# First mixture of a two-layer language-model tower: inner units weighed before the second product, second weights held stationary

## The chip, the cores and the metric

The kernel runs on one core of one Trainium2 chip. The metric is the device time of one execution in microseconds; smaller is better. Engines are named as the profile names them: PE is TensorE, with PEld its weight loads, DVE is VectorE, ACT is ScalarE, POOL is GpSimd, SP issues DMAs.

## The reference

16 sequences of 128 tokens with 64 channels (2048 rows of 64) pass a token embedding, a landmark attention, then a block with rotary attention and a mixture of 8 experts, then a second layer with attention and a mixture of 6 experts. The change is about the first mixture:

```python
flat = _rmsnorm(x, ln2_w).reshape(-1, Cx)
probs = jax.nn.softmax(flat @ router_w.T, axis=-1)
tp, ti = jax.lax.top_k(probs, TOPK)                      # TOPK = 2
tp = tp / (jnp.sum(tp, axis=-1, keepdims=True) + 1e-09)
weights = jnp.sum(tp[..., None] * jax.nn.one_hot(ti, NE, dtype=flat.dtype), axis=1)
out = jnp.zeros_like(flat)
for e in range(NE):                                      # NE = 8
    hh = jax.nn.silu(flat @ w1[e].T) * (flat @ w3[e].T)  # 170 inner units
    out = out + weights[:, e:e + 1] * (hh @ w2[e].T)
return x + out.reshape(Bx, Tx, Cx)
```

Every expert is computed for every token; the routing weight is zero for all but two. The second mixture has the same form with 6 experts of 64 units in three pairs, biases and a small router network.

## The kernel before, in words

The 16 sequences are worked in four groups (q or g, 0 to 3) of four blocks of 128 tokens, 512 tokens a group. The program is a list of steps, `ORDER`. Every engine walks the same list and issues its own part of each step, so the list fixes the order in every queue; semaphores carry the dependences. The list comes from two tables of slots (`FIRST` for the steps up to the first router, `SECOND` for the second layer) and spacings per group. Names of steps: F4a and F4e split the normed rows into a high and a low part and transpose them, F4b makes the router's logits, R0 is the first router (21 small operations of VectorE on one batch of two groups, `ROUTER_OPS`), M0 is one chunk of the first mixture, A1 and A2 are the second layer's attention, M1 its norm and router logits, R1 its router, L1 to L3 its expert products, W the weighing of an expert pair, Z the last sum and the store.

The 8 experts' 170 inner units are cut in 11 chunks of 128 or fewer rows a group (`CHUNKS`): "f" is the first 128 units of one expert, "r" holds the last 42 of three experts (two in the last). There are 44 chunks in all. One chunk (step M0) is: two first products of 512 tokens (`u1` and `u3`, weights split in high and low part, two matmuls each, into two banks that alternate between chunks), the SiLU of u1 on ScalarE into `gate`, the product of u3 and gate on VectorE into `hid` (L1186). Two chunks behind (`LAG0`) follow the second products of TensorE, function `part`: for each of the four blocks the 128x128 piece of `hid` is stationary and 64 or 128 columns of w2 move, tokens come out in the partitions, and two experts fill a bank ("pair"). VectorE weighs a finished pair with the routing weights (`weigh`, L1092, 128x512), GpSimd adds the pairs (L628), VectorE folds the two halves and adds the residual (`finish`). A pair of the profile's records stands for one such matmul in float32.

Other places that the text names: L801 is the SiLU, L1249 every matmul of the helper `mm`, L1046 and L1082 operations of the router, L1163 the residual after the attention's projection, L1006 a norm's centring, L1244 the last addition. GpSimd also makes each norm's inverse root (`inverse_root`, L585 and L593).

## Time and profile before

| | us |
|---|---|
| median of 3 runs (lowest, highest) | 305.17 (303.48, 307.44) |
| the profiled execution | 305.29 |
| its span, first to last instruction | 303.5 |
| TensorE busy in the span | 250.9 |
| TensorE weight loads busy | 185.4 |
| VectorE busy | 170.2 |
| ScalarE busy | 109.9 |
| GpSimd busy | 78.1 |

The profiled execution is one run of the program with the hardware profiler; times in the rows are from its first instruction. Busy time is the union of an engine's instructions. Matmuls are pipelined: a record lasts longer than the array is held, so the distance from one start to the next is what a product costs in a row of them. Instructions of one form that follow one another are merged into one row with their count.

### The profile page before, as it was taken

The numbers are of one execution on the slowest core, as the hardware profiler recorded it, in microseconds if no ns is written. First come the engines' busy times: TensorE is split into PE (matmuls) and PEld (weight loads), VectorE is DVE, ScalarE is ACT, GpSimd is POOL, SyncE is SP. The second block draws the span as 40 slices with busy tenths as digits, with TensorE's granted clock in tenths as the row PEclk, the third lists the DMA queues.
The fourth block names the chain that finished last, engine by engine and source line by source line (L and its number), as shares of the span: only waits on it lengthen the run. The fifth ranks groups of instructions, "written<-read, shape, count | busy, mean of one in ns | idle before, by whom it ended". The sixth has DMA issues, their size and how long they took to land.

```text
span 303.5 us, 4792 instructions
## 1 busy us (share of the span) xinstructions
PE 250.9 (83%) x1779; PEld 185.4 (61%) x1783; DVE 170.2 (56%) x420; ACT 109.9 (36%) x241; POOL 78.1 (26%) x121
## 2 busy tenths in 40 slices
PE   2659999788788759999889998899979559979891
PEld 1553553446566547899778797778858325636551
DVE  5648866553573465454785365633743653554964
ACT  3245413324535524424524723246325132432300
POOL 7091005751233022003103130402311230231133
PEclk9999989999999985999999999999979559986996
DMA  6602000000000000000000000000000000000001
GB/s 190 264 0 75 2 2 0 2 2 0 2 2 2 1 2 0 0 2 0 0 2 0 1 3 0 2 0 2 0 0 0 0 1 2 0 2 17 0 17 35
DMA packets 3990, 4.81 MB, mean 16 GB/s; under 512 B 2813, under 2 KB 3073, under 8 KB 3841
## 3 DMA queue, kind: packets, MB, share of 16 engines
q1 hardware_dynamic: 3668, 4.32, 4.3%
q10 hardware_dynamic: 301, 0.21, 0.3%
q8 instruction: 14, 0.23, 0.3%
q14 instruction: 7, 0.06, 0.1%
HBM read 4.00 MB, written 0.52 MB: 15 GB/s over the span
## 4 chain that ended last, share of the span: by engine, by line
PE 47%; DVE 29%; ACT 8%; issue 7%; POOL 5%; DMA 2%; POOLq 0%; SPq 0%; DVEq 0%; ACTq 0%
PE bank L1249 41%; DVE smax L1148 3%; DVE arena L1186 3%; ACT later L801 2%; POOL ninv L593 2%; DMA arena<-x_row 2%; PE bank L1375 2%; DVE later L1092 2%; ACT arena L774 1%; ACT L801 1%; DVE ncen L1006 1%; DVE xhl L1023 1%; DVE ynorm L1017 1%; POOL inv L562 1%; DVE x L1201 1%
## 5 line engine op out<-in xcount | busy, mean ns | idle before, releaser
L1249 PEld LDWEIGHTS bank<-w_sb,arena 128*128 128x128 f32 x416 | 54.6, 196 | 3.9
L1186 DVE TENSOR_TENSOR arena<-bank,later 128x512 f32<-128x512 f32 x44 | 30.0, 690 | 46.7 <-ACT later L801 41.0
L1249 PE MATMUL bank<-w_sb,arena 128*128 128x64 f32 (+1 forms) x416 | 53.2, 275 | 0.0
L1249 PE MATMUL bank<-xT,w_h 128*128 128x512 f32 x88 | 40.5, 460 | 2.6 <-DVE arena L1186 1.4
L801 ACT ACTIVATE later<-bank 128x512 f32<-128x512 f32 x44 | 25.8, 595 | 30.7 <-PE bank L1249 30.3
L1249 PE MATMUL bank<-xT,w_l 128*128 128x512 f32 x88 | 36.1, 410 | 0.0
L1249 PE MATMUL bank<-ident_b 128*128 128x512 bf16 x83 | 23.7, 425 | 0.4 <-DVE feats L992 0.4
L585 POOL TENSOR_SCALAR nve<-nss 128x4 f32<-128x4 f32 x16 | 3.5, 219 | 77.5 <-DVE nss L1012 77.2
L1249 PEld LDWEIGHTS bank<-xT,w_h 128*128 128x128 f32 x88 | 17.6, 200 | 8.8 <-issue 4.5
L628 POOL TENSOR_TENSOR shared<-shared,later 128x512 f32<-128x512 f32 x8 | 10.2, 1275 | 47.9 <-DVE later L1092 47.9
L1375 PE MATMUL bank<-ident,xhl 128*128 128x128 f32 x48 | 8.5, 306 | 14.3 <-DVE xhl L1023 14.2
L593 POOL TENSOR_TENSOR ninv<-nve,half_neg 128x4 f32<-128x4 f32 (+1 forms) x16 | 19.3, 1208 | 1.3
L1249 PEld LDWEIGHTS bank<-xT,w_l 128*128 128x128 f32 x88 | 17.7, 201 | 2.2
L1375 PEld LDWEIGHTS bank<-ident,xhl 128*128 128x128 f32 x48 | 5.6, 153 | 17.7 <-issue 16.0
L1236 DVE TENSOR_SCALAR arena<-bank,mix_w 128x512 f32<-128x512 f32 x12 | 9.0, 748 | 11.6 <-PE bank L1249 11.5
L1249 PE MATMUL bank<-arena,mix_w 128*128 128x512 f32 x24 | 14.6, 692 | 1.0 <-DVE arena L1236 1.0
L1249 PE MATMUL bank<-mix_w,arena 128*128 128x128 f32 x96 | 14.8, 301 | 0.0
L1249 PEld LDWEIGHTS bank<-mix_w,arena 128*128 128x128 f32 x96 | 12.4, 202 | 3.1 <-issue 3.1
L1148 DVE TENSOR_REDUCE smax<-bank 128x4 f32<-128x512 f32 x16 | 9.9, 684 | 6.6 <-PE bank L1249 6.6
L1249 PEld LDWEIGHTS bank<-ident_b 128*128 128x128 bf16 x83 | 8.2, 106 | 8.8 <-issue 2.9
L730 ACT ACTIVATE yT<-ncen 128x256 f32<-128x256 f32 x16 | 6.7, 417 | 18.5 <-DVE ncen L1006 17.1
L628 POOL TENSOR_TENSOR shared<-later 128x512 f32<-128x512 f32 x4 | 5.3, 1330 | 29.3 <-DVE later L1092 29.3
(291 smaller groups left out, 466.9 us busy)
## 6 DMA issues: line engine op xcount, KB each, us to landing
later<-w SPq DMA_DIRECT2D x1, 1408.0 KB, 8.5
arena<-x_row SPq DMA_DIRECT2D x4, 256.0 KB, 5.1
mix_w<-mixw SPq DMA_DIRECT2D x1, 598.5 KB, 9.5
w_sb<-w SPq DMA_DIRECT2D x1, 512.0 KB, 3.1
out<-h SPq DMA_DIRECT2D x4, 128.0 KB, 2.0
wo_pair<-ffnw SPq DMA_DIRECT2D x8, 4.0 KB, 1.6
ffn_w<-ffnw SPq DMA_DIRECT2D x1, 117.0 KB, 5.6
att_w<-attw ACTq DMA_DIRECT2D x1, 112.8 KB, 5.0
```

Source lines behind the costliest of these rows:

```text
L562: pool.tensor_tensor(inv0[:], var0e[:], half_neg[:], ALU.pow).then_inc(s.inv0_ok, 1)
L585: ins = pool.tensor_scalar(nve[n][g][:, 0], nss[n][g], 1.0 / C, eps, ALU.mult, ALU.add)
L593: pool.tensor_tensor(ninv[n][g][:, 0:k].rearrange("p a b -> p (a b)"), nve[n][g][:, 0:k].rearrange("p a b -> p (a b)"), half_neg[:, 0:k * ...
L628: pool.tensor_tensor(acc[q], weighted[0] if j == 1 else acc[q], weighted[j], ALU.add).then_inc(s.acc0_ok, 1)
L730: act.activation(nsq[n][g], xres[g] if n == 1 else ncen[n][g], ACT.Square).then_inc(s.nsq_ok, 1)
L801: read(act.activation(gate[g % 3], at(("u1", g))[:], ACT.Silu), ("u1", g))
L1092: read(tt(weighted[j], at(("pair", q, j))[:].rearrange("p (t e c) -> p t e c", t=GT, e=2), bc(grp(rs[0].w, q)[:, :, 2 * j:2 * j + 2], C), ...
L1148: read(dve.tensor_reduce(smax[g][:, h], sc, AX.X, ALU.max), ("s", g, h))
L1186: tt(hid[n], at(("u3", g))[:], gate[g % 3], ALU.mult).then_inc(s.hid_ok, 1)
L1236: read(dve.tensor_scalar(hid2[t % 2], at(("h2c",) + g)[:], mixp("eb2")[:, g[1]:g[1] + 1], 0.0, ALU.add, ALU.max), ("h2c",) + g)
L1249: return pe.matmul(o, l, r, start=start, stop=True, skip_group_check=True)
L1375: ins = pe.transpose(at(key)[:, P * i:P * i + P], xhl[split_of[n]][g][:, i].rearrange("p a b -> p (a b)").bitcast(F32), ident[:])
```

## The change

The routing weight moves from the end of the expert to its inner units. After a router batch VectorE leaves its 8 x 8 weights per token row in `weights`; TensorE transposes them (new step WT0), ScalarE copies them out, and SP writes them to a scratch tensor in memory. For each chunk SP then loads the weights of the chunk's experts for the group's 512 tokens, the same row in every partition of that expert, into one of seven buffers `wb` (256 KB a chunk, one DMA for an "f" chunk, two or three for an "r" chunk). GpSimd multiplies `hid` by it in place. The second product (function `second`) now has 64 columns of w2 stationary and the 512 tokens of `hid` moving, and all 11 chunks of a group add up in one bank, even chunks in its lower 64 partitions and odd ones in its upper 64. They are issued in pairs four chunks behind the first products (`LAG_W2`). At a group's end ScalarE copies the bank (step MC), four matmuls against a matrix of two stacked identities (`fold`) add the halves and turn them to tokens (step MF), and VectorE adds the residual. For the "r" chunks GpSimd adds the w2 rows of the three experts into one 64-column piece once (they fill different partitions).

The chunk's two banks are now 4 to 7 instead of 0 to 3, and the second layer's steps use others too. The second layer's router runs in three batches (groups 0 and 1, group 2, group 3) instead of two. The slots of both tables and the spacings have new numbers, of which the diff shows the row with F4a:

```diff
-PAIR_CHUNKS = [[0, 1, 2], [0, 3, 4, 5], [4, 6, 7], [8, 9, 10]]
-PART_AFTER = [[(0, 0)], [(0, 1)], [(0, 2)], [(1, 0), (1, 3)], [(1, 4)], [(1, 5)], [(2, 4), (2, 6)], [(2, 7)], [(3, 8)], [(3, 9)],
-              [(3, 10)]]
-LAG0 = 2
-
-LAST_PAIR = [n // 2 if kind == "f" else min(3 * n + 2, NE0 - 1) // 2 for kind, n in CHUNKS]
+MIXES = NG * NCH
+LAG_W2 = 4
+NHID, NWB, NGATE = 8, 7, 3
+
+ROUTED = [[(0, 2), (2, 2)], [(0, 2), (2, 1), (3, 1)]]
 PIECE_AT = [0, 2, 8, 14, 21]
...
+def second_after(t):
+
+    c = t - LAG_W2
+    if not 0 <= c < MIXES or c % NCH % 2:
         return []
-    q, n = divmod(t, NCH)
-    return [(q, j, c, c == PAIR_CHUNKS[j][0], c == PAIR_CHUNKS[j][-1]) for j, c in PART_AFTER[n]]
-
-
-
-
+    return [c] if c % NCH == NCH - 1 else [c, c + 1]
+
+
...
+def loads_of(c):
+
+    kind, m = CHUNKS[c % NCH]
+    if kind == "f":
+        return [(m, 0, P)]
+    es = range(3 * m, min(3 * m + 3, NE0))
+    return [(e, REM * i, P if e == es[-1] else REM * i + REM) for i, e in enumerate(es)]
+
+
+def landed(c):
+
+    return 16 * sum(len(loads_of(k)) for k in range(c % NWB, c + 1, NWB))
...
-    "F4a": 40.34, "F4e": 42.71, "R0": 49.31, "F4b": 46.5,
...
+    "F4a": 40.17, "F4e": 43.06, "R0": 48.79, "F4b": 47.21, "WT0": 54.78,
...
-        hid = work[0:NCH]
-        weighted = [later[:, 512 * i:512 * i + 512].rearrange("p (t e c) -> p t e c", t=GT, e=2) for i in range(4)]
-        acc = [shared[:, 512 * g:512 * g + 512].rearrange("p (t e c) -> p t e c", t=GT, e=2) for g in range(NG)]
+        gate = [later[:, 2048 + 512 * i:2560 + 512 * i] for i in range(NGATE)]
+        hid = work[2:8] + work[0:2]
+        wb = [later[:, 512 * i:512 * i + 512] for i in range(4)] + [shared[:, 512 * i:512 * i + 512] for i in range(3, 6)]
...
+            def load_weights(c):
+
+                if c >= NWB:
+                    sp.wait_ge(s.gw_ok, c - NWB + 1)
+                q = c // NCH
+                for e, lo, hi in loads_of(c):
+                    row = 8 * e + GT * (q % 2)
+                    part = scratch[q // 2, row:row + GT].rearrange("b t -> (b t)")
+                    sp.dma_start(wb[c % NWB][lo:hi], part.partition_broadcast(hi - lo)).then_inc(wb_in[c % NWB], 16)
+
             for step, g in ORDER:
-                if step == "Z":
+                if step == "WT0":
+                    wait_read(sp, ("WT0", g))
+                    sp.dma_start(scratch[g], weights_T[g][:]).then_inc(weights_out[g], 16)
+                    if g == 0:
+                        sp.wait_ge(s.w13_lo, 2)
+                        sp.wait_ge(weights_out[0], 16)
+                        for c in range(NWB):
+                            load_weights(c)
+                elif step == "M0" and g + NWB < MIXES:
+                    if g + NWB == 2 * NCH:
+                        sp.wait_ge(weights_out[1], 16)
+                    load_weights(g + NWB)
...
+                    if g == 3:
+                        pool.wait_ge(s.w2_in, 16)
+                        for m in range(3):
+                            for k, e in enumerate(range(3 * m + 1, min(3 * m + 3, NE0))):
+                                if k:
+                                    pool.wait_ge(s.w2_sum, 2 * m + k)
+                                whole, piece = (w2_sb[:, 512 + C * n:512 + C * n + C] for n in (3 * m, e))
+                                pool.tensor_tensor(whole, whole, piece, ALU.add).then_inc(s.w2_sum, 1)
...
                 elif step == "M0":
-                    for q, j, n, first, last in parts_after(g - LAG0 - 1):
-                        if last and j:
-
-                            wait_read(pool, ("pair", q, j))
-                            if j > 1:
-                                pool.wait_ge(s.acc0_ok, 3 * q + j - 1)
-                            pool.tensor_tensor(acc[q], weighted[0] if j == 1 else acc[q], weighted[j],
-                                               ALU.add).then_inc(s.acc0_ok, 1)
+                    c = g - 1
+                    if 0 <= c < MIXES:
+
+                        pool.wait_ge(s.hid_ok, c + 1)
+                        pool.wait_ge(wb_in[c % NWB], landed(c))
...
+                elif step == "MC":
+                    wait_full(act, ("acc", g))
+                    if g >= 2:
+
+                        wait_full(act, ("tok", g - 2))
+                    read(copy(acc_s[g % 2], at(("acc", g))[:]), ("acc", g))
+                elif step == "WT0":
+                    wait_full(act, ("WT0", g))
+                    read(copy(weights_T[g][:], at(("WT0", g))[0:NE0 * 8, 0:P]), ("WT0", g))
...
-            def weigh(q, j):
-
-                dve.wait_ge(s.router0, ROUTER_OPS * (q // 2 + 1))
-                wait_full(dve, ("pair", q, j))
-                if q >= 1:
-
-                    dve.wait_ge(s.acc0_ok, 3 * (q - 1) + max(j, 1))
-                read(tt(weighted[j], at(("pair", q, j))[:].rearrange("p (t e c) -> p t e c", t=GT, e=2),
...
                 elif step == "M0":
-                    if g < NG * NCH:
-                        q, n = divmod(g, NCH)
-                        if q >= 1:
-
-                            wait_full(dve, ("pair", q - 1, LAST_PAIR[n]))
+                    if g < MIXES:
+                        if g >= NHID:
+
+                            second_read(dve, g - NHID)
+                        elif g == 7:
+
+                            wait_full(dve, ("yt", NG - 1))
                         wait_full(dve, ("u3", g))
                         wait_read(dve, ("u1", g))
 
-                        tt(hid[n], at(("u3", g))[:], gate[g % 3], ALU.mult).then_inc(s.hid_ok, 1)
-                    for q, j, n, first, last in parts_after(g - LAG0 - 1):
-                        if last:
-                            weigh(q, j)
-                            if j == 0 and q:
-                                finish(q - 1)
-                    if g == NG * NCH + LAG0:
-                        finish(NG - 1)
+                        tt(hid[g % NHID], at(("u3", g))[:], gate[g % NGATE], ALU.mult).then_inc(s.hid_ok, 1)
+                elif step == "MF":
+                    wait_full(dve, ("tok", g))
+                    dve.wait_ge(s.h12_ok, g + 1)
+                    tk = at(("tok", g))[:, 0:GT * C].rearrange("p (t c) -> p t c", t=GT)
+                    read(tt(grp(h2, g), tk, grp(h12, g), ALU.add), ("tok", g))
...
-            def part(q, j, n, first, last):
-
-                key = ("pair", q, j)
-                if first:
-                    wait_free(pe, key)
+            def second(c):
+
+                q, n = divmod(c, NCH)
+                half = C * (n % 2)
                 kind, m = CHUNKS[n]
-                es = [m] if kind == "f" else [e for e in (2 * j, 2 * j + 1) if e // 3 == m]
-                off = 0 if kind == "f" else 512
-                for i in range(GT):
-                    lo = 2 * C * i + C * (es[0] - 2 * j)
-                    ins = mm(at(key)[:, lo:lo + C * len(es)], hid[n][:, P * i:P * i + P],
-                             w2_sb[:, off + C * es[0]:off + C * (es[-1] + 1)], start=(first and i == 0))
-                if last:
-                    written(ins, key)
...
-                    if todo:
-                        pe.wait_ge(s.hid_ok, g - LAG0 + 1)
-                    for p in todo:
-                        part(*p)
+                    pair = second_after(g)
+                    if pair:
+                        if pair[0] == 0:
+                            pe.wait_ge(s.w2_sum, 5)
+                        pe.wait_ge(s.gw_ok, pair[-1] + 1)
+                    for c in pair:
+                        second(c)
+                elif step == "MF":
+                    wait_read(pe, ("acc", g))
+                    wait_free(pe, ("tok", g))
+                    if g == 0:
+                        pe.wait_ge(s.fold_ok, 1)
+                    for i in range(GT):
+                        ins = mm(at(("tok", g))[:, C * i:C * i + C], acc_s[g % 2][:, P * i:P * i + P], fold[:], start=(i == 0))
+                    written(ins, ("tok", g))
```

**What the order shows.** TensorE, a stretch between two chunks early in the mixture, where second products stand. Before (arena is `hid`, w_sb the second weights, w_h and w_l the first weights' parts):

```order
L1249 MATMUL bank<-xT,w_h 128x512
L1249 MATMUL bank<-xT,w_l 128x512
L1249 MATMUL bank<-xT,w_h 128x512
L1249 MATMUL bank<-xT,w_l 128x512
L1249 MATMUL bank<-w_sb,arena 128x128 x4
L1249 MATMUL bank<-xT,w_h 128x512
L1249 MATMUL bank<-xT,w_l 128x512
L1249 MATMUL bank<-xT,w_h 128x512
L1249 MATMUL bank<-xT,w_l 128x512
L1249 MATMUL bank<-w_sb,arena 128x64 x4
```

Now:

```order
L1323 MATMUL bank<-xT,w_h 128x512
L1323 MATMUL bank<-xT,w_l 128x512
L1323 MATMUL bank<-xT,w_h 128x512
L1323 MATMUL bank<-xT,w_l 128x512
L1323 MATMUL bank<-arena,w_sb 64x512 x2
L1323 MATMUL bank<-xT,w_h 128x512
L1323 MATMUL bank<-xT,w_l 128x512
L1323 MATMUL bank<-xT,w_h 128x512
L1323 MATMUL bank<-xT,w_l 128x512
L1323 MATMUL bank<-xT,w_h 128x512
```

What moved: behind every chunk's four first products stood four or eight products with `hid` stationary; now two products with w2 stationary stand behind every second chunk, and none in between.

GpSimd, from the last inverse roots ahead of the mixture into it. Before (later and shared hold weighed pairs and their sums):

```order
L593 TENSOR_TENSOR ninv<-nve,half_neg 128x4
L620 TENSOR_TENSOR h<-h,ncen 128x256
L628 TENSOR_TENSOR shared<-later 128x512
L628 TENSOR_TENSOR shared<-shared,later 128x512 x2
L585 TENSOR_SCALAR nve<-nss 128x4
L593 TENSOR_TENSOR ninv<-nve,half_neg 128x4
L628 TENSOR_TENSOR shared<-later 128x512
L628 TENSOR_TENSOR shared<-shared,later 128x512 x2
L635 TENSOR_TENSOR h<-h,ynorm 128x256
L585 TENSOR_SCALAR nve<-nss 128x4
L593 TENSOR_TENSOR ninv<-nve,half_neg 128x4
```

Now (arena is `hid`, later and shared hold the loaded weights):

```order
L704 TENSOR_TENSOR h<-h,ncen 128x256
L661 TENSOR_SCALAR nve<-nss 128x4
L669 TENSOR_TENSOR ninv<-nve,half_neg 128x4
L704 TENSOR_TENSOR h<-h,ncen 128x256
L711 TENSOR_TENSOR arena<-arena,later 128x512 x4
L711 TENSOR_TENSOR arena<-arena,shared 128x512 x3
L711 TENSOR_TENSOR arena<-arena,later 128x512 x4
L711 TENSOR_TENSOR arena<-arena,shared 128x512 x3
L711 TENSOR_TENSOR arena<-arena,later 128x512 x3
L661 TENSOR_SCALAR nve<-nss 128x4
L669 TENSOR_TENSOR ninv<-nve,half_neg 128x4
```

What moved: one multiplication a chunk, 17 of them ahead of the second layer's first inverse root (the last two rows), where three additions stood.

VectorE, the end of the first router batch, shortly ahead of the first chunk. Before:

```order
L1058 TENSOR_REDUCE route_best<-route_key 128x8
L1023 TENSOR_TENSOR xhl<-ynorm,xhl 128x4x64
L1060 TENSOR_TENSOR route_one<-route_key,route_best 128x64
L1061 SCALAR_TENSOR_TENSOR route_rest<-route_one,route_p 128x64
L1062 TENSOR_REDUCE route_max<-route_rest 128x8
L1063 TENSOR_TENSOR route_eq<-route_rest,route_max 128x64
L1064 TENSOR_TENSOR route_key<-route_eq,rev_iota 128x64
L1065 TENSOR_REDUCE route_best<-route_key 128x8
L1163 TENSOR_TENSOR ncen<-bank,x 128x256
L1067 TENSOR_TENSOR route_one<-route_key,route_best 128x64
```

Now:

```order
L1156 TENSOR_REDUCE route_best<-route_key 128x8
L1114 TENSOR_TENSOR xhl<-ynorm,xhl 128x4x64
L1158 TENSOR_TENSOR route_one<-route_key,route_best 128x64
L1168 TENSOR_TENSOR route_both<-route_one 128x64
L1169 TENSOR_TENSOR route_pw<-route_p,route_both 128x64
L1170 TENSOR_REDUCE route_sum<-route_pw 128x8
L1171 TENSOR_SCALAR route_den<-route_sum 128x8
L1172 RECIPROCAL route_deni<-route_den 128x8
L1174 TENSOR_TENSOR weights<-route_pw,route_deni 128x8x8
L1237 TENSOR_TENSOR ncen<-bank,x 128x256
```

What moved: the split of group 2's rows (xhl) now stands one routing piece later, and the residual of group 3 (ncen from a bank) behind the whole batch and not in its middle.

## Rows read from the trace of the kernel before

**Rows 1.** The page: busy time by engine, and GB/s in 40 slices.

```profile
PE 250.9 (83%) x1779; PEld 185.4 (61%) x1783; DVE 170.2 (56%) x420; ACT 109.9 (36%) x241; POOL 78.1 (26%) x121
...
GB/s 190 264 0 75 2 2 0 2 2 0 2 2 2 1 2 0 0 2 0 0 2 0 1 3 0 2 0 2 0 0 0 0 1 2 0 2 17 0 17 35
```

**Rows 2.** Busy time by stretch (from:to, length, then each engine, clock, DMA).

```profile
116.00:232.00 116.00, 107.43 (x684) 92.78 (x684) 62.45 (x128) 47.63 (x90) 23.28 (x26) 0.96 0.00 1
...
232.00:303.50 71.50, 54.37 (x245) 34.46 (x244) 40.82 (x102) 17.84 (x45) 16.92 (x18) 0.80 0.04 8
```

**Rows 3.** Line L1186, the chunk's product: durations, first and last start.

```profile
L1186 DVE TENSOR_TENSOR arena<-bank,later x44: 679/692/693, 119.3 to 229.7; 128x512 f32<-128x512 f32 x44
```

**Rows 4.** Groups of instructions by line and shape: count, busy us, mean ns, idle before.

```profile
L1249 PEld LDWEIGHTS bank<-w_sb,arena 128*128 128x128 f32 x416 | 54.6, 196 | 3.9
...
L801 ACT ACTIVATE later<-bank 128x512 f32<-128x512 f32 x44 | 25.8, 595 | 30.7 <-PE bank L1249 30.3
...
L1092 DVE TENSOR_TENSOR later<-bank,route_w 128x512 f32<-128x512 f32 x16 | 10.9, 682 | 1.2 <-PE bank L1249 1.2
```

**Rows 5.** TensorE in order of time, middle stretch: start, us, instructions merged.

```profile
128.56 1.89 PE L1249 MATMUL bank<-w_sb,arena 128*128 128x64 f32 x16
...
130.26 0.48 PE L1249 MATMUL bank<-xT,w_h 128*128 128x512 f32 x1
...
131.28 1.00 PE L1249 MATMUL bank<-w_sb,arena 128*128 128x64 f32 x8
...
132.09 0.48 PE L1249 MATMUL bank<-xT,w_h 128*128 128x512 f32 x1
...
133.10 1.00 PE L1249 MATMUL bank<-w_sb,arena 128*128 128x64 f32 x8
```

**Rows 6.** TensorE in order of time, a second-layer product of 512 columns.

```profile
257.82 1.02 PE L1249 MATMUL bank<-arena,mix_w 128*128 128x512 f32 x2
...
258.78 0.50 PE L1249 MATMUL bank<-b_hl,ones 33*128 33x512 f32 x1
```

**Rows 7.** TensorE in order of time: products on parts of the array, each with its successor.

```profile
74.55 1.08 PE L1249 MATMUL bank<-arena,v_pad 128*32 128x128 f32 x32
75.56 0.33 PE L1249 MATMUL bank<-qkv_h,xT 128*128 128x128 f32 x1
...
164.40 0.65 PE L1249 MATMUL bank<-x,l1a 64*64 64x256 f32 x4
164.97 0.50 PE L1249 MATMUL bank<-xT,w_h 128*128 128x512 f32 x1
```

**Rows 8.** GpSimd and VectorE in order of time, two GpSimd additions.

```profile
142.18 1.28 POOL L628 TENSOR_TENSOR shared<-shared,later 128x512 f32<-128x512 f32 x1 [4.18 <-DVE later L1092]
142.26 1.27 DVE L1046 TENSOR_TENSOR route_lsub<-route_logit,route_lmax 128x64 f32<-128x64 f32 x1
...
175.98 1.29 POOL L628 TENSOR_TENSOR shared<-shared,later 128x512 f32<-128x512 f32 x1 [6.87 <-DVE later L1092]
...
176.35 0.42 DVE L1214 TENSOR_TENSOR ynorm<-bank,o1inv 128x256 f32<-128x256 f32 x1 [0.37 <-PE bank L1249]
```

**Rows 9.** VectorE's last routing operation of batch 0; TensorE's first chunk.

```profile
116.73 0.22 DVE L1082 TENSOR_TENSOR route_w<-route_pw,route_deni 128x64 f32<-128x64 f32 x1
...
117.20 0.77 PE L1249 MATMUL bank<-xT,w_h 128*128 128x512 f32 x1
```

**Rows 10.** DMA issues: KB each, median us from issue to landing.

```profile
arena<-x_row SPq DMA_DIRECT2D x4, 256.0 KB, 5.1
...
out<-h SPq DMA_DIRECT2D x4, 128.0 KB, 2.0
```

**Rows 11.** VectorE in order of time: the last group in the second layer.

```profile
241.66 0.42 DVE L1006 SCALAR_TENSOR_TENSOR ncen<-nsum,h 128x256 f32<-128x256 f32 x1
...
279.35 0.18 DVE L1028 COPY route_logit<-bank 128x24 f32<-128x24 f32 x1 [0.23 <-PE bank L1249]
...
300.68 0.43 DVE L1244 TENSOR_TENSOR h<-shared,h 128x256 f32<-128x256 f32 x1
```

146 lines of the change are left out of this document (88 added, 58 removed), and 10 rows, old and new, of tables (FIRST, SECOND).

## The prediction

> **What bounds the kernel now.** I read the page first, then the busy time by stretch, then the groups of one line, then single stretches in order of time. On the page TensorE is busy 83% of the span [rows 1]. By stretch the program falls in three. Up to 117 us comes everything ahead of the first mixture; from 117 to about 232 us the 44 chunks of the first mixture run, with the steps of the second layer threaded between them; the rest is the second layer's end. In the middle stretch TensorE is busy 107.4 of 116 us, VectorE 62.5, ScalarE 47.6 and GpSimd 23.3, at a granted clock of 0.96 [rows 2]; the 44 chunk products on VectorE begin 119.3 to 229.7 us into the span [rows 3]. So the middle stretch is TensorE's, and what a change takes from TensorE there comes off the time until another engine or a wait takes over. The last stretch (71.5 us) has TensorE busy 54.4 at a granted clock of 0.80 [rows 2]: dependences bind it, not throughput.
>
> **TensorE's second products, removed.** Before, every chunk's inner units are the stationary operand, in four 128x128 pieces per part, and the second weights move past them: 416 records of at most 128 columns [rows 4]. In steady flow eight of them take 0.81 us from the first one's start to the next block's (131.28 to 132.09), sixteen 1.70 us (128.56 to 130.26) [rows 5], so 0.10 to 0.106 us each: 416 x 0.104 = 43.3 us. The first products, 1.01 us a chunk (132.09 to 133.10) [rows 5], stay.
>
> **Second products, added.** Now one chunk is one product with 64 columns of weights stationary and 512 columns moving. The nearest row is the second layer's full-width product of the same type, two records and 0.96 us to the next block's start [rows 6]. Chunks go in pairs that write the two halves of the partitions. Do two such products run side by side? Four records on quarters of the array took 0.57 us to the next start where two in a row of 256 columns are half of 0.96, that is 0.48; and 32 records that write four different groups of partitions took 1.01 us, 0.03 each, where the full-width ones above take 0.10 [rows 7]. Both say side by side, and the excess of the first (0.09 us) is what entering and leaving such a mode costs at most. So a mixture group of 11 chunks is five pairs and a single, six times about 1.0 us: 24 x 1.0 = 24 us (23 to 25; 44 x 0.96 = 42 if pairs don't overlap). The four products that fold an accumulator's halves and turn it to tokens are 32 records a program at 0.104, 3.3 us; two transposes of the routing weights 0.2 us. TensorE's sum: -43.3 + 24 + 3.5 = **-15.8 us**. A rule bears on the pairs. The Trainium skill, "TensorEngine Tiling (Array Packing)", section "Key Properties", says that changing the tiling mode drains the engine, which speaks against 24 small visits to a tiled mode. The excess of [rows 7] is all that the trace shows of such a drain: 0.09 us a visit or 2.2 us in all, so 25 us by the rule and 23 without it.
>
> **VectorE and ScalarE.** VectorE loses 16 weighings of 0.68 us (10.9 us) [rows 4] and one of two additions per group, and gains nothing of that size: 62.5 becomes about 50 us in the stretch. ScalarE gains four copies of a bank, like its 0.6 us ones [rows 4], 2.4 us on 47.6. Neither is a bound.
>
> **GpSimd** gets the weighing: 44 multiplications of 128x512. Its additions of that shape took 1.28 us [rows 8], so 56 us; 11 or 12 such additions leave (14 us). 23.3 becomes about 65 of some 107 us. It keeps pace with a chunk every 2.4 us, but its queue is now always part filled: the inverse roots of the second layer's norms stand behind one multiplication each, 0 to 1.3 us later than before, and TensorE's later steps wait for them. The table of slots puts about as many chunks between these steps as before, but chunks are now shorter, so this cover does not grow.
>
> **The two engines hold each other up.** VectorE's subtraction of 128x64 from two tiles in SBUF took 1.27 us beside a GpSimd addition of 1.28 us that had begun 0.08 us ahead of it, and ended with it; a product with one operand from a bank, begun inside a GpSimd addition, took its plain 0.42 us [rows 8]. So the chunk's own product (bank and gate) is free of it, and what suffers is the routing chain and the norms: by the order about 26 such operations stand in the stretch, 12 of them in the second routing batch between chunks 8 and 13. With GpSimd busy six tenths of the time and half an addition left on average, each loses about 0.4 us, 10 us on VectorE in all, against 3 to 4 us now. Most of that lies in VectorE's slack. The dense place does not: five chunks' products (3.4 us), 21 routing operations at 0.22 us [rows 9] (4.7 us) and some 6 us of holds are 14 us where TensorE needs about 9 us for five chunks. I charge 2 us there (bounds 0 and 6). How far this goes is the slower rival below.
>
> **The start.** The routing of batch 0 ended at 116.95 and the first chunk began at 117.20 [rows 9], with nobody waiting for the routing. Now TensorE transposes the weights ahead of its first chunk, and VectorE does the split of group 2 and the residual of group 3 behind routing pieces that used to follow them: **+1 us** (0 to 2). The weights then go to memory, back and into 128 partitions: copy, a write (the output's writes took 2.0 us), loads of 256 KB (5.1 us from issue to landing, four in a row) [rows 10], a multiplication of 1.28 us twice: 9 to 10 us after the transpose. TensorE wants the first pair after five chunks' first products and the transposes of group 3, 6 to 7 us later; that group's split now comes later too. **+3 us** (0 to 6). After that loads run seven chunks ahead, and 44 x 256 KB is 11.3 MB, or 105 GB/s over 107 us, where the page shows 264 GB/s in its second slice [rows 1]. I charge nothing.
>
> **The end.** The second layer's last group starts when its tokens are summed: centring at 241.66, its router logits at 279.35, last addition 300.68 [rows 11]. The steps between are the same ones and in much the same interleaving; the final part of 21 us is seven more sets of expert products on TensorE. Three routing batches instead of two let group 2 be weighed earlier but add a chain of 21 operations, 5 us of VectorE. Net 0 (-3 to +3). The sum of group 3 no longer waits for two passes of VectorE and three of GpSimd: **-1.5 us**.
>
> **The sum** on the profiled execution (305.29 us, 1.8 of them outside its span of 303.5; the median of the three runs is 305.17): 305.3 - 15.8 + 1 + 3 + 2 - 1.5 = 294.0. **Forecast 294 us**, its own range 290 to 298. The rest of the order's new waits (the delay of the inverse roots) I set at 0 to +4 and keep in that range.
>
> **Rivals.** (a) *All of the gain arrives.* The start's stalls vanish in work that TensorE can do anyway and the shorter end counts fully: 305.3 - 15.8 - 1.5 = 288. For it: TensorE's present waits are small. Against: every producer stays as slow as it was while TensorE's cover shrinks by 0.36 us a chunk. (b) *The freed time turns into waits for GpSimd's queue.* Four groups with two inverse roots each, every one late by a whole multiplication, 8 x 1.3 = 10 us, less the 4 us that the forecast's range holds: 300 to 301. (c) *The lock makes it slower.* If the holds fall on VectorE just ahead of a chunk's product, with TensorE only two chunks ahead by its banks, 26 x 1.28 = 33 us can reach TensorE: up to 294 - 2 + 33 = 325, some 312 at six tenths of it. It decides the sign when more than (305.3 - 292) / 26 = 0.5 us of each hold is passed on. For it: the 1.27 us row of [rows 8]. Against: the two-chunk distance is over 2 us, more than one hold. The Trainium skill, "SBUF — State Buffer", section "Who interferes with whom", says that a VectorE operation with two SBUF inputs and a GpSimd operation that reads SBUF exclude one another, the second to issue standing still for the whole of the first; by that rule each hold can be a whole multiplication, 33 us, and not the 0.4 us each of my sum. (d) *Pairs don't overlap*: +18 us, 308 with the waits partly absorbed. The two blocks of [rows 7] speak clearly against. (e) *The weights arrive late*: decided when loads move under 105 GB/s; at 95 GB/s 44 loads need 119 us, so about 305.
>
> **How the numbers follow.** Forecast 0.38, (a) 0.20, (b) 0.20, (c) 0.10, (d) 0.05, (e) 0.07. About 2% (6.1 us) is what a measurement of this kernel can tell from no change: below 299.1 is faster. That takes the forecast, (a) and a fifth of (b): 0.62. The same: the rest of (b), (e), half of (d) and a little of (c), 0.26. Slower: 0.12. The range from 282 (under rival a, with a gain of the router batches at its bound) to 307 leaves out most of (c) and (d).
>
> **What would show it.** TensorE busy about 16 us less from the first chunk to the last; the new product in two records of about 0.65 us, with pairs whose starts are a few ns apart; 44 multiplications of 1.28 us on GpSimd; first to last chunk product 100 to 104 us apart (now 110.4 [rows 3]). The steps fail if the paired products start half a microsecond apart, if VectorE's routing operations average over 0.6 us, if waits for the loads appear past the first pair, or if the stretch behind the last chunk grows by more than 3 us.

## The result

The median is 296.42 us for the changed kernel (four runs, 293.87 to 298.76) and 305.18 us for the one before (four runs, 303.48 to 307.44): a ratio of 0.967, 95% interval 0.962 to 0.973, so 3.3% faster. On a second chip, six runs of the changed kernel gave 296.85 us beside 304.78 us of seventeen of the kernel before, a ratio of 0.973 (0.967 to 0.980). The forecast was 294.0 us (range 282 to 307); the profiled execution took 293.87 us with a span of 292.1. The ratios, here and below, leave out runs in which the chip's clock was disturbed; the medians and ranges are of all runs. Each run also has a mean granted clock, and the time goes with it: the changed kernel took 293.87, 295.97, 296.87 and 298.76 us at 0.954, 0.936, 0.931 and 0.926. So where a comparison is close I set runs of equal clock beside each other.

### The profile page after: what moved, and what is told of

The parts are those of the page before. It is cut to its first block, busy times and chain, and to the rows that moved or that the text cites. A ratio compares the mean times of both kernels' runs of the same rounds, so it can differ in the third digit from the quotient of the medians.

```text
span 292.1 us, 4337 instructions
## 1 busy us (share of the span) xinstructions
PE 232.4 (80%) x1485; PEld 140.8 (48%) x1489; DVE 169.4 (58%) x421; ACT 113.0 (39%) x249; POOL 121.7 (42%) x159
## 4 chain that ended last, share of the span: by engine, by line
PE 49%; DVE 24%; issue 11%; ACT 8%; POOL 6%; DMA 1%; DVEq 0%; ACTq 0%; POOLq 0%
PE bank L1323 44%; DVE arena L1262 3%; PE bank L1449 2%; ACT later L883 2%; POOL ninv L669 2%; DVE arena L968 1%; DVE xhl L1114 1%; ACT k_pad L906 1%; POOL k_pad L685 1%; POOL q_pad L683 1%; DVE x L1275 1%; DMA tok_w<-tokw 1%; POOL inv L637 1%; DVE smax L1222 1%; DVE ynorm L1108 1%
## 5 line engine op out<-in xcount | busy, mean ns | idle before, releaser
L1262 DVE TENSOR_TENSOR arena<-bank,later 128x512 f32<-128x512 f32 x44 | 30.0, 690 | 38.0 <-ACT later L883 35.5
L1323 PE MATMUL bank<-xT,w_h 128*128 128x512 f32 x88 | 39.5, 448 | 4.1 <-DVE arena L1262 2.1
L711 POOL TENSOR_TENSOR arena<-arena,later 128x512 f32<-128x512 f32 x26 | 33.5, 1299 | 21.7 <-DVE arena L1262 17.5
L1323 PE MATMUL bank<-arena,w_sb 128*64 128x512 f32 x88 | 27.7, 660 | 0.0
L711 POOL TENSOR_TENSOR arena<-arena,shared 128x512 f32<-128x512 f32 x18 | 23.4, 1316 | 6.1 <-DVE arena L1262 5.9
L733 ACT ACTIVATE xT<-bank 128x512 fp32r<-128x512 f32 x12 | 7.2, 602 | 19.9 <-PE bank L1449 19.8
L1323 PE MATMUL bank<-arena,mix_w 128*128 128x512 f32 x24 | 12.5, 601 | 2.0 <-DVE arena L1310 2.0
L1323 PE MATMUL bank<-mix_w,arena 128*128 128x128 f32 x96 | 13.9, 288 | 0.0
L1323 PEld LDWEIGHTS bank<-mix_w,arena 128*128 128x128 f32 x96 | 11.6, 191 | 2.8 <-issue 2.7
L942 ACT ACTIVATE arena<-bank,mix_w 128x512 f32<-128x512 f32 x12 | 8.2, 681 | 11.2 <-PE bank L1323 11.2
L683 POOL TENSOR_TENSOR q_pad<-shared 128x256 f32<-128x256 f32 x4 | 3.2, 811 | 20.9 <-DVE shared L1211 20.9
```

Source lines behind the costliest of these rows:

```text
L683: pool.tensor_tensor(q_pad[g % 2][:, :, :, 0:HD], rope1[g][:, :, 0:NH], rope2[g][:, :, 0:NH], ALU.add)
L711: pool.tensor_tensor(hid[c % NHID], hid[c % NHID], wb[c % NWB], ALU.mult).then_inc(s.gw_ok, 1)
L733: return act.activation(dst, src, ACT.Copy)
L942: read(act.activation(hid1[t % 2], at(("h1c",) + g)[:], ACT.Relu, bias=mixp("eb1")[:, g[1]:g[1] + 1]), ("h1c",) + g)
L1262: tt(hid[g % NHID], at(("u3", g))[:], gate[g % NGATE], ALU.mult).then_inc(s.hid_ok, 1)
L1323: return pe.matmul(o, l, r, start=start, stop=True, skip_group_check=True)
```

## The profile after

The page of the changed kernel, the lines that answer to [rows 1], with the granted clock in 40 slices between them.

```profile
PE 232.4 (80%) x1485; PEld 140.8 (48%) x1489; DVE 169.4 (58%) x421; ACT 113.0 (39%) x249; POOL 121.7 (42%) x159
...
PEclk9999998997999998599989999999999799999997
...
GB/s 170 301 0 17 62 0 2 2 0 2 0 2 2 2 1 0 28 261 218 109 91 102 171 75 103 142 132 95 74 0 1 0 0 2 1 0 0 3 18 54
```

TensorE's busy time fell by 18.5 us and GpSimd's rose by 43.6. The loads of the weights move up to 261 GB/s where there was next to nothing. Next the line of the chunk's product, which was L1186 in [rows 3] and is L1262 now.

```profile
L1262 DVE TENSOR_TENSOR arena<-bank,later x44: 678/691/693, 123.0 to 223.3; 128x512 f32<-128x512 f32 x44
```

From first to last product there are 100.3 us where there were 110.4. The first comes 3.7 us later, the last 6.4 us earlier. To see where the rest went, I cut both kernels at the start of TensorE's first chunk and at about the end of the last chunk's product: first before, then after (columns: from:to, length, then busy time of TensorE, its weight loads, VectorE, ScalarE, GpSimd, the granted clock, DMA share, GB/s).

```profile
117.20:230.40 113.20, 104.69 (x668) 90.36 (x669) 60.56 (x122) 46.03 (x89) 22.37 (x25) 0.97 0.00 1
230.40:303.50 73.10, 55.91 (x254) 35.69 (x254) 41.68 (x104) 18.33 (x46) 17.83 (x18) 0.80 0.04 8
```

```profile
120.86:224.00 103.14, 88.33 (x373) 48.69 (x374) 56.00 (x101) 46.60 (x91) 61.98 (x56) 0.96 0.37 113
224.00:292.10 68.10, 51.90 (x254) 31.84 (x254) 45.08 (x124) 20.80 (x52) 18.92 (x19) 0.95 0.04 8
```

The difference of the spans, 11.4 us, is the sum of four parts that answer to the terms of the forecast:

| part | forecast | measured |
|---|---|---|
| TensorE's busy time in the mixture | -15.8 | 88.33 - 104.69 = -16.4 |
| the start of the first chunk | +1 | 120.86 - 117.20 = +3.7 |
| time in the mixture in which TensorE isn't busy | +3 (weights' trip) +2 (holds) | 14.8 - 8.5 = +6.3 |
| behind the last chunk's product | -1.5 | 68.1 - 73.1 = -5.0 |
| sum | -11.3 | -11.4 |

The sum is right and so, nearly, is its first term. The start and the end are not, their errors cancel, and the third has its size from another source than the forecast gave. Another profiled execution of the changed kernel (span 293.4 us) gives -15.2, +2.9, +7.1 and -4.9 for the four parts, so each is good to about 1 us. The experiments are about where each comes from.

**The pairs.** The groups of the new second product and of its weighing, in the form of [rows 4]:

```profile
L1323 PE MATMUL bank<-arena,w_sb 128*64 128x512 f32 x88 | 27.7, 660 | 0.0
...
L711 POOL TENSOR_TENSOR arena<-arena,later 128x512 f32<-128x512 f32 x26 | 33.5, 1299 | 21.7 <-DVE arena L1262 17.5
```

TensorE's multiplications were never idle ahead of a second product (0.0), so neither the loads nor GpSimd's queue were late for it; four of its weight loads waited 1.5 us in all for GpSimd, under products that were still running. In order of time, TensorE in a steady stretch (start, us, instruction; a row of x4 is one pair):

```profile
157.49 0.40 PE L1323 MATMUL bank<-xT,w_l 128*128 128x512 f32 x1
157.81 1.08 PE L1323 MATMUL bank<-arena,w_sb 128*64 128x512 f32 x4
158.82 0.50 PE L1323 MATMUL bank<-xT,w_h 128*128 128x512 f32 x1
159.16 0.40 PE L1323 MATMUL bank<-xT,w_l 128*128 128x512 f32 x1
159.39 0.40 PE L1323 MATMUL bank<-xT,w_h 128*128 128x512 f32 x1
...
160.56 0.40 PE L1323 MATMUL bank<-xT,w_l 128*128 128x512 f32 x1
160.89 1.08 PE L1323 MATMUL bank<-arena,w_sb 128*64 128x512 f32 x4
```

From one pair to the next there are 3.08 us, and eight records of the first products between them at 0.233 us (six from 159.16 to 160.56) make 1.87. A pair costs 1.21 us: 1.01 from its start to the next block's, and the rest on its two sides, where 0.33 and 0.34 us stand in place of 0.23. A group's last chunk, which has no partner, costs the same 1.21 us (2.14 us from 176.97 to the next pair, with four records between), so there are 24 visits of one price.

**The second routing batch.** GpSimd, VectorE and TensorE in order of time, beside the routing of groups 2 and 3 (as in [rows 8]):

```profile
137.85 1.30 POOL L711 TENSOR_TENSOR arena<-arena,later 128x512 f32<-128x512 f32 x1 [0.54 <-DVE arena L1262]
137.93 1.30 DVE L1137 TENSOR_TENSOR route_lsub<-route_logit,route_lmax 128x64 f32<-128x64 f32 x1
...
139.26 0.26 ACT L875 ACTIVATE route_ex<-route_lsub 128x64 f32<-128x64 f32 x1 [1.01 <-DVE route_lsub L1137]
139.53 1.28 ACT L883 ACT_TABLE_LOAD   x1
...
140.83 1.09 ACT L883 ACTIVATE later<-bank 128x512 f32<-128x512 f32 x2
141.48 0.50 PE L1323 MATMUL bank<-xT,w_h 128*128 128x512 f32 x1 [0.64 <-ACT later L883]
...
142.32 1.29 POOL L711 TENSOR_TENSOR arena<-arena,later 128x512 f32<-128x512 f32 x1 [3.18 <-DVE arena L1262]
...
142.64 1.05 DVE L1145 TENSOR_TENSOR route_p<-route_ex,route_inv 128x64 f32<-128x64 f32 x1
...
145.34 0.59 PE L1323 MATMUL bank<-xT,w_h 128*128 128x512 f32 x1 [1.78 <-DVE arena L1262]
```

Read it as a chain. A subtraction that takes 0.22 us elsewhere takes 1.30 beside a multiplication of GpSimd. The exponential waits 1.01 us for it, SiLU comes 1.28 us of table loading behind the exponential, and TensorE's next chunk waits for SiLU. A second hold (1.05) is followed by TensorE's wait of 1.78 us for a chunk product that stands behind the routing in VectorE's queue.

In the whole mixture 12 operations of VectorE without an operand from a bank took 0.64 to 1.48 us instead of 0.22 or 0.42, 9.4 us over in all: 5 in this routing batch, 7 in the norms and splits. The kernel before had four such, 4.0 us over.

GpSimd's queue is not late for the norms either. VectorE and GpSimd at a norm's inverse root:

```profile
160.14 0.42 DVE L1103 TENSOR_REDUCE nss<-yT 128x4 f32<-128x256 f32 x1 [0.48 <-ACT yT L812]
160.65 0.19 POOL L661 TENSOR_SCALAR nve<-nss 128x4 f32<-128x4 f32 x1 [1.35 <-DVE nss L1103]
...
161.98 1.48 DVE L1275 TENSOR_TENSOR x<-ncen,ninv 128x256 f32<-128x256 f32 x1
```

The root begins 0.09 us after the sum that it needs, and so do the other four behind it in the mixture. What is late is VectorE's next operation (1.48 us instead of 0.42).

**The start.** VectorE and TensorE ahead of the first chunk (compare [rows 9]):

```profile
114.44 0.23 DVE L1151 TENSOR_TENSOR route_one<-route_key,route_best 128x64 f32<-128x64 f32 x1
...
115.73 0.22 DVE L1156 TENSOR_REDUCE route_best<-route_key 128x8 f32<-128x64 f32 x1
115.98 0.42 DVE L1114 TENSOR_TENSOR xhl<-ynorm,xhl 128x256 fp32r<-128x256 f32 x1
...
116.55 1.09 PE L1449 MATMUL bank<-ident,xhl 128*128 128x128 f32 x4 [3.89 <-DVE xhl L1114]
...
120.86 0.77 PE L1323 MATMUL bank<-xT,w_h 128*128 128x512 f32 x1
```

The kernel before ran group 2's split at 112.33, so it comes 3.65 us later, as does the first chunk. Six routing operations (114.44 to 115.98, 1.5 us) now stand ahead of it, as the prediction's order said. The other 2.1 us are older: the fourth group's first reduction of scores started at 97.52 before and at 100.0 now. Not all of that is the new order's. In the other execution of the changed kernel the reduction started at 98.65, the split at 115.22 and the first chunk at 120.10, so the slip is 1.4 us there. The execution shown had two stretches of 3.4 us at half clock ahead of this place (from 43 and from 67 us), the other one and the kernel before had one each.

## The experiments

In the table, the mixture is cut as above; "idle" is the part of it in which TensorE isn't busy, and the last column is the stretch behind it. The last three columns are of the profiled execution.

| kernel | median us (runs) | ratio to before, 95% | its time, clock | mixture: TensorE busy + idle | behind |
|---|---|---|---|---|---|
| changed kernel | 296.42 (4) | 0.967 (0.962 to 0.973) | 293.87, 0.954 | 88.3 + 14.8 | 68.1 |
| the same again | 296.85 (6) | 0.973 (0.967 to 0.980) | 295.12, 0.948 | 89.5 + 15.6 | 68.2 |
| one half | 309.12 (4) | 1.015 (1.008 to 1.021) | 315.57, 0.911 | 103.9 + 10.6 | 74.6 |
| no weighing | 284.87 (4) | 0.937 (0.932 to 0.942) | 284.71, 0.952 | 86.6 + 8.4 | 67.9 |
| fours | 302.9 (4) | 0.981 (0.970 to 0.992) | 296.5, 0.925 | 84.9 + 16.2 | 72.4 |
| weighing in halves | 294.87 (4) | 0.966 (0.957 to 0.974) | 293.28, 0.936 | 89.2 + 11.9 | 69.3 |
| weighing in quarters | 298.2 (6) | 0.978 (0.971 to 0.985) | 297.08, 0.931 | 88.4 + 14.5 | 67.6 |
| weighing on VectorE | 302.4 (12) | 0.993 (0.988 to 0.997) | 299.53, 0.943 | 90.3 + 18.8 | 67.7 |
| old due times | 299.63 (4) | none | 300.96, 0.926 | 89.5 + 19.2 | 71.2 |
| old due times, two batches | 300.03 (6) | 0.976 (0.968 to 0.984) | 297.37, 0.948 | 89.3 + 18.8 | 68.5 |
| two batches alone | 308.09 (4) | none | 311.15, 0.894 | 92.8 + 17.7 | 72.6 |
| filled wait | 301.09 (4) | 0.985 (0.977 to 0.994) | 309.54, 0.894 | 88.1 + 16.5 | 72.8 |
| before, with GpSimd load | 316.42 (4) | 1.041 (1.031 to 1.051) | 316.86, 0.895 | 113.8 + 10.9 | 72.2 |

**Do the pairs run side by side?** All chunks in the lower half of the rows, so that they can't (lines shortened; the copy of the bank and the fold read 64 rows as well):

```
-                half = C * (n % 2)
+                half = 0
...
-hid[c % NHID], start=(n < 2))
+hid[c % NHID], start=(n == 0))
```

> The changed kernel, but every chunk's inner units lie in the lower 64 partitions, so that the two products of a pair use the same half of the rows and can't run beside each other; nothing else moves, and the fold reads 64 rows. Theory (the pairs running side by side are what frees TensorE): 88 products of some 0.52 us one after the other instead of 44 pairs of some 0.7 to 1.1 us. TensorE's busy time goes from 232 us to about 250, and since TensorE waits for others only some 10 us in the mixture, the time goes from 296 to 306 to 314. Rival (the gain comes from somewhere else, fewer instructions or the shorter end, and the bound of the mixture is another engine): within 3 us of the changed kernel, 294 to 300.

The expectation counts 88 products; they are 88 records of 44 products, in 20 pairs and 4 single ones. It took 309.12 us, 12.7 more, and 13.6 more at equal clock (307.47 against 293.87 at 0.955 and 0.954). The granted clock within its mixture was 0.97, so that the low mean of this execution (0.911) comes from outside it. The group of the second products has the same records at much the same length each and is 16.9 us busier (it was 27.7 above):

```profile
L1323 PE MATMUL bank<-arena,w_sb 128*64 128x512 f32 x88 | 44.6, 627 | 0.0
```

So the overlap frees 16.9 us of TensorE, and without it the changed kernel is slower than the one before. Of these 16.9 us some 4 lie where TensorE waits anyway: idle time falls from 14.8 to 10.6.

**What does the weighing cost?** GpSimd multiplies 8 of the 512 columns and the other 504 stay unweighed (lines shortened).

```
-pool.tensor_tensor(hid[c % NHID], hid[c % NHID], wb[c % NWB], ALU.mult)
+pool.tensor_tensor(hid[c % NHID][:, 0:8], hid[c % NHID][:, 0:8], wb[c % NWB][:, 0:8], ALU.mult)
```

> The changed kernel, but GpSimd multiplies only 8 of the 512 columns of each chunk: the weighing of the inner units by their router weight is left out of the rest. Theory A (GpSimd's 44 multiplications of 1.28 us hold VectorE up, and through it TensorE, by some 4 us in the routing of group 1): the operations of over 0.9 us on VectorE at 138 to 152 fall below 0.6 us and the time to 290 to 293. Theory B (the queue of GpSimd is itself late for TensorE): waits of the second products go as well and it falls further, to 286 to 289. Rival (GpSimd's work is covered): 295 to 297.

284.87 us, 11.6 less than the changed kernel, which is under the bound of theory B, though the waits that this theory names did not exist. At equal clocks (0.952 and 0.954) the two profiled spans are 283.0 and 292.1, a difference of 9.1. The mixture, cut as above:

```profile
120.10:215.10 95.00, 86.56 (x373) 48.58 (x373) 46.73 (x101) 46.46 (x91) 16.88 (x56) 0.97 0.42 123
```

Of 8.1 us in the mixture 6.4 are TensorE's idle time. With 8.4 us idle it stands where the kernel before stood (8.5), although the weights still make their whole trip. TensorE's waits in the second routing batch (141.48 to 152.39) were 3.3 us in the changed kernel and are 0.95 here; those for the norms (163.51, 187.88, 203.74, 219.11) were 6.3 and are 3.3. VectorE does the same 101 operations in 46.7 us instead of 56.0: GpSimd held it for 9.3 us. The norms show it without any chain to follow, first in the changed kernel, then here (groups of the mixture's stretch):

```profile
L1097 DVE SCALAR_TENSOR_TENSOR ncen<-nsum,h 128x256 f32<-128x256 f32 x5 | 3.4, 686 | 0.2
L1275 DVE TENSOR_TENSOR x<-ncen,ninv 128x256 f32<-128x256 f32 x3 | 3.2, 1071 | 0.0
```

```profile
L1097 DVE SCALAR_TENSOR_TENSOR ncen<-nsum,h 128x256 f32<-128x256 f32 x5 | 2.1, 424 | 0.2
L1275 DVE TENSOR_TENSOR x<-ncen,ninv 128x256 f32<-128x256 f32 x3 | 1.3, 419 | 0.0
```

The chunk's product, which reads a bank, kept its 0.69 us in both.

**Is it the holds, or the dependence on GpSimd?** The kernel before, with one such multiplication per chunk that nobody waits for, on a tile `spare` of its own that is set to 1 at the start:

```
+                    if 1 <= g <= NG * NCH:
+                        pool.wait_ge(s.hid_ok, g)
+                        pool.wait_ge(s.spare_ok, g)
+                        pool.tensor_tensor(spare[:], spare[:], spare[:], ALU.mult).then_inc(s.spare_ok, 1)
```

> The kernel before the change, with one GpSimd multiplication of 128x512 per chunk on a tile of its own that nobody reads, released by the chunk's product as the weighing is in the changed kernel. Its time stands against the kernel before. Theory A (GpSimd's wide operation shuts VectorE out while it runs, whoever reads its result): VectorE's product of 0.69 us and the routing's small operations show up to 1.3 us, and the time is 4 to 9 us longer, 309 to 314, as taking the columns out of the weighing gave 11.5 us back. Theory B (what costs is the wait for the weighed units on TensorE or the loads of the weights): within 2 us, 303 to 307.

316.42 us, 11.9 more than the 304.52 beside it, and more than theory A's 309 to 314. The chunk's product kept its 0.69 us, against that theory. In time, GpSimd's load costs as much in the old kernel, where no engine needs its result, as in the new one; but the cost is made up differently. Its mixture:

```profile
117.63:242.30 124.67, 113.75 (x668) 98.18 (x669) 65.60 (x122) 46.43 (x89) 67.66 (x68) 0.89 0.00 1
```

VectorE's work grew by 5.0 us and TensorE's idle time by only 2.4 (8.5 to 10.9). The other 9.1 us are TensorE's own busy time, at a granted clock of 0.89 instead of 0.97. One place shows both, with VectorE and GpSimd in order of time:

```profile
188.48 2.26 POOL L628 TENSOR_TENSOR spare<-spare 128x512 f32<-128x512 f32 x2
188.69 1.15 DVE L1108 TENSOR_TENSOR h<-shared,h 128x256 f32<-128x256 f32 x1
189.75 1.26 DVE L1024 TENSOR_TENSOR ynorm<-ncen,ninv 128x256 f32<-128x256 f32 x1
```

An addition and a multiplication of 0.42 us take 1.15 and 1.26. TensorE stands for 3.06 us behind them, until 193.25, and gets half the clock for 3.4 us from about 194 and for 13.7 us from 207. The runs had 0.88 to 0.90 where the kernel before had 0.909 to 0.935. That the wait brought the clock down is a reading of this sequence, not shown. Nor does this run part the holds wholly from GpSimd's queue, in which the old kernel's additions now stand behind the load.

**Shorter instructions on GpSimd.** Each weighing as two instructions of 256 columns:

```
+                        for lo in (0, 256):
+                            part = pool.tensor_tensor(hid[c % NHID][:, lo:lo + 256], hid[c % NHID][:, lo:lo + 256], wb[c % NWB][:, lo:lo + 256], ALU.mult)
+                        part.then_inc(s.gw_ok, 1)
```

> The changed kernel with each weighing of 128x512 as two GpSimd instructions of 256 columns. Theory A (VectorE waits for a whole GpSimd instruction to end): the longest hold falls from 1.3 to some 0.75 us while GpSimd's busy time grows by some 5 to 9 us, and 1 to 4 us come back: 292.5 to 295.5. Rival 1 (VectorE loses in step with the time that GpSimd works, not with the length of one instruction): 296 to 299. Rival 2 (GpSimd is late for TensorE's pairs): 299 to 304, with TensorE waiting for the weighing in front of the second products.

294.87 us. The interval of its ratio overlaps that of the changed kernel, but runs of equal clock say the same: 293.28 against 295.97 and 297.67 at 0.936 and 0.937, 293.5 against 296.04 at 0.942 and 0.943 (297.67 and 296.04 are from the second chip). That is 2.5 to 4.4 us less. The runs of the halves had the lower clocks, though (0.904 to 0.942, the changed kernel 0.926 to 0.954), and if the halves bring that about, equal clocks flatter them: by medians it is 1.6 to 2.0 us. The gain is likely, not shown clear of noise. Idle time in the mixture is 11.9 us instead of 14.8. The holds end with the half they meet:

```profile
137.77 0.80 DVE L1139 TENSOR_TENSOR route_lsub<-route_logit,route_lmax 128x64 f32<-128x64 f32 x1
...
141.99 0.50 DVE L1147 TENSOR_TENSOR route_p<-route_ex,route_inv 128x64 f32<-128x64 f32 x1
142.53 0.66 DVE L1149 TENSOR_TENSOR route_eq<-route_p,route_inv 128x64 f32<-128x64 f32 x1
```

As four instructions of 128 columns (the same edit, with `(0, 128, 256, 384)` and 128):

> The changed kernel with each weighing of 128x512 as four GpSimd instructions of 128 columns. A GpSimd instruction took 758 ns with 256 columns, 1299 ns with 512, so some 490 ns with 128, 1.95 us for the four, against the 2.27 us from chunk to chunk. Theory A (the hold of one VectorE operation ends with the GpSimd instruction it meets): no operation of the routing is above 0.55 us, and at an equal granted clock the time is 0 to 1.5 us under that with two halves, 2.5 to 4 us under the changed kernel: 292 to 295. Rival 1 (VectorE meets the next quarter as often as it is let go by the last, so the hold per operation shrinks no further, and only GpSimd's longer work counts): 295 to 298. Rival 2 (GpSimd is late for TensorE's pairs, with 86% of its time in the weighing): 298 to 304, with TensorE waiting for the weighed units.

298.2 us; runs at 0.925 took 295.92 and 297.11 us, one at 0.931 took 297.08 (the halves 296.23 at 0.924, the changed kernel 296.87 and 297.81 at 0.931). So nothing is gained over halves, and theory A's limit of 0.55 us failed at once, as the timeline of GpSimd and VectorE shows:

```profile
140.56 3.38 POOL L712 TENSOR_TENSOR arena<-arena,later 128x128 f32<-128x128 f32 x8
...
141.53 2.50 DVE L1139 TENSOR_TENSOR route_lsub<-route_logit,route_lmax 128x64 f32<-128x64 f32 x1
```

One operation of 0.22 us stood through five or six quarters and was let go when the row of eight had ended. Behind rows of four quarters VectorE did get in between (0.38 and 0.45 us). Idle time is back at 14.5 us. GpSimd's weighing took 76 us instead of 57, but TensorE did not wait for it.

**The weighing on VectorE**, behind the next chunk's product:

```
+                    c = g - 1
+                    if 0 <= c < MIXES:
+                        dve.wait_ge(s.hid_ok, c + 1)
+                        dve.wait_ge(wb_in[c % NWB], landed(c))
+                        tt(hid[c % NHID], hid[c % NHID], wb[c % NWB], ALU.mult).then_inc(s.gw_ok, 1)
```

> The changed kernel with the weighing of all 44 chunks on VectorE instead of GpSimd, each behind the next chunk's product. Theory A (GpSimd's wide operations hold up those of VectorE that read two tiles of the memory; without them VectorE has room: 61 of 116 us busy in the mixture, and 44 times 0.69 us, 30 us, more makes 78%): some 9 us come back as without the weighing, and 2 to 6 of them go to the longer queue of VectorE: 289 to 294. Rival 1 (the queue of VectorE bounds the mixture in the routing and centring stretches, where it is 70% busy already at 142 to 170): 296 to 302. Rival 2 (both cancel): 294 to 297.

302.4 us, 5.5 more than the changed kernel on the same chip; at equal clocks it is 2.2 to 3.7 (299.53 against 296.04 at 0.943, 299.86 against 297.67 at 0.937, 301.53 against 297.81 at 0.932 and 0.931). The mixture has VectorE busy 70.8 of 109.0 us and TensorE idle for 18.8. A queue with gaps of a third is still too slow where its work is dense: TensorE waited 1.55 us for a chunk product in the routing (before 146.59) and 2.52 us for a norm (before 164.76).

**Fewer visits.** Second products in runs of four, four and three instead of pairs, 12 visits instead of 24 (the steps MC and MF are due two chunks earlier behind a group's last chunk, to fit the new lag):

```
-LAG_W2 = 4
+LAG_W2 = 6
...
-    if not 0 <= c < MIXES or c % NCH % 2:
-        return []
-    return [c] if c % NCH == NCH - 1 else [c, c + 1]
+    if not 0 <= c < MIXES or c % NCH % 4:
+        return []
+    return [c, c + 1, c + 2] + [c + 3] * (c % NCH < 8)
```

> The changed kernel with the second products in runs of four, four and three chunks instead of pairs: 12 visits instead of 24, so half the changes between a full tile of weights and the half ones. Theory (a visit costs a fixed part: the pair takes 1.2 us against 0.65 us for its columns at full clock): 12 visits less at 0.25 to 0.5 us each, 3 to 6 us of TensorE, of which some 2 to 4 us reach the end: 292 to 294. Rival 1 (the two halves don't drain between visits; the pair's time is its columns and two weight loads): 295 to 298. Rival 2 (the longer lag makes the two latest chunks of a group, and the end of the last, come later): 297 to 300.

In the mixture TensorE was busy 3.4 us less (88.3 to 84.9), 0.29 us for each visit saved, and idle 1.4 us more. A visit of four chunks takes 1.87 us from its start to the next block's, a pair 1.01. The stretch behind took 72.4 us at a granted clock of 0.88 instead of 68.1 at 0.95, and all four runs had low clocks (0.925, 0.920, 0.888, 0.858: 296.5, 300.12, 305.68, 312.51 us). So the fixed part of a visit is shown; whether its saving is of use is not, since in these runs the clock took back more than it.

**The start and the batches.** The changed kernel with the old due times ahead of the mixture, and then with two batches of the second layer's router as well. (The first layer's router has two batches in every kernel. The expectation of "two batches alone" below takes the batches for the first mixture's, and so does a rival of the run with both; that is a mistake.)

```
-"first1": 8.41, "first2": 17.46, "first3": 26.11
+"first1": 8.46, "first2": 17.07, "first3": 25.74
...
-ROUTED = [[(0, 2), (2, 2)], [(0, 2), (2, 1), (3, 1)]]
+ROUTED = [[(0, 2), (2, 2)], [(0, 2), (2, 2)]]
```

(and the table of the first steps, whole, as before, with the transpose of the weights at 53.4).

> The changed kernel with the due times of the steps ahead of the mixture (first table and the spacing of the groups in them) as they were before the change. Theory (the 3.7 us that the first chunk comes later stem from the other order of these steps, 2.5 us of it by the fourth group's scores): the first chunk at 117.5 to 119 and the time 1 to 3 us less, 293.5 to 295.5. Rival 1 (they stem from the routing of group 0 and the half-clock stretch at 67): the first chunk at 120 to 121 and 295.5 to 297.5. Rival 2 (the new order suits the new first batch and the old one makes it wait): 297 to 300.

> The changed kernel with both the router in two batches and the due times of the steps ahead of the mixture as they were before the change; the new second product and its weighing stay. Theory (batches and due times belong together, and the change of both brings nothing or little): 295 to 298, with the first chunk at 117 to 119.5. Rival 1 (the new batches and due times bring 2 to 5 us, since the second batch is through before chunk 11 needs it): 299 to 302. Rival 2 (they cost, by the 3.7 us that the first chunk comes later): 291 to 294.

The first chunk began at 119.26 and 119.03, 0.8 to 1.8 us ahead of the changed kernel's two executions (120.10 and 120.86); group 3's scores begin at 97.5 and 97.7, where they did before (97.52). The other 2 us are the weights' transpose, for which TensorE waited 2.23 us from about 115 in both. But both lose more than this further on. TensorE in order of time, with old due times and two batches:

```profile
144.01 1.08 PE L1323 MATMUL bank<-arena,w_sb 128*64 128x512 f32 x4
150.38 0.42 PE L1601 MATMUL bank<-ident,weights 128*64 128x128 f32 x1 [5.29 <-DVE weights L1174]
```

The weights of the first router's second batch are transposed in front of chunk products in TensorE's queue, and it stood 5.3 us in both runs until the routing had made them; the changed kernel's wait in this place is 0.73 us (1.23 in its other execution). The due time of this transpose, 53.4, is these runs' own choice, since the kernel before has no such step, and they test it along with the old times. The whole of the run with both is 0.6 to 2.3 us slower than the changed kernel at equal clocks on one chip (297.37 against 295.12 at 0.948, 294.87 against 293.42 at 0.953, 298.3 against 297.67 at 0.936 and 0.937). By medians it is 3.2 us, but the ratios' intervals overlap, so I call it a small gain for the new due times and batches together, likely under 2.5 us. The batches alone show nothing: the fastest runs are 294.7 us with three (0.954) and 294.87 with two (0.953), and the stretch behind the mixture, at a clock of 0.95, took 68.1 and 68.2 us with three, 68.5 with two.

Two batches alone say less than meant:

> The changed kernel with the router of the first mixture in two batches of two groups, as it was before the change, instead of three. Theory (what one more batch costs on VectorE, some 20 small operations, the earlier start of the mixture doesn't need): within 1.5 us of the changed kernel, 295 to 298. Rival 1 (the third batch costs what its operations take, some 6 us of VectorE and 3 us of idle TensorE): 291 to 294. Rival 2 (the second batch of two groups waits for group 3 and the mixture behind it waits too): 299 to 303.

308.09 us, but the run also set the spacing of the routing pieces back (1.12 to 1.07), for both routers, and a routing piece had moved ahead of group 2's split in VectorE's order. TensorE waited 5.4 us for the split instead of 3.9, and the first chunk came at 126.4. Most of that lateness is the clock's: it was half from 104 us on, and two kernels with the changed kernel's own order there and the same low clock (one half, quarters) had their first chunk at 124.7 and 124.8. Three of the four runs had clocks of 0.894 to 0.899. It tests that order and the clock, not the batches.

**Filling a wait.** Fourteen idle multiplications on TensorE ahead of group 2's transpose:

```
-("t", 0): 3}
+("t", 0): 3, ("xt2", 2): 14}
```

> The changed kernel with 14 more multiplications of the identity on TensorE, into a bank that nobody reads, in the 4.05 us in which it waits for VectorE ahead of group 2's last transpose (at 112 in the profile of after); the granted clock fell to 0.5 for 10.2 us from 114.8, right behind that wait. Theory (what falls behind the idle time doesn't fall where there is none): the 10.2 us at half clock at 114.8 go or shrink to 3.4 or 6.8, worth 2 to 5 us: 291.5 to 294.5. Rival 1 (the clock falls for what lies further back, or falls later instead): 295 to 298. Rival 2 (the fill delays the transpose it stands ahead of): 297 to 299.

301.09 us. At a clock of 0.936 it took 298.72, the changed kernel 295.97 (and 297.67 at 0.937). In the profiled run the stretch of half clock behind the wait was 6.8 us instead of 10.2, but 27.3 us at half clock had come from 68 on, before the fill ran. What it tells is that the fill is no gain; why is open.

## Why the prediction was right, and which of its steps were not

- *TensorE's sum* (-15.8) holds: -16.4, and -15.2 in the other execution. The pairs overlap, which the run in one half shows. Two sizes in it were off and nearly cancel, which is luck. A visit costs 1.21 us, not 1.0: 24 x 0.21, 5 us more. And the first products were kept at the 1.01 us a chunk of [rows 5], a size that holds where second products stand behind every chunk; with nothing between them they take four times 0.233, 0.93 us: 44 x 0.08, some 3.5 us less. The Trainium skill's rule in "TensorEngine Tiling (Array Packing)", "Key Properties", that a change of mode drains the engine, fits: 0.29 us for each visit saved in the run with fours, three times the 0.09 us that the prediction had from [rows 7]. It isn't all the drain's: behind the full-tile second products of the kernel before, too, the first record took 0.32 us to the next start instead of 0.23 (132.09 to 132.41).
- *The weights' trip* (+3) failed: it costs next to nothing. GpSimd waited for loads for 4.2 us in two places at the start, but TensorE waited for none of the second products. The first pair ran at 129.67 with no wait for weights; what was left of this term is the wait for group 3's split, 1.45 us ahead of 127.25, where the kernel before had 0.6. Without the wide weighing, but with the whole trip, TensorE's idle time in the mixture is back at 8.4 us, the 8.5 of the kernel before.
- *The holds* (+2) failed by what they left out. The dense routing place, which was charged 2 us, cost 2.4 (3.3 against 0.95 without the wide weighing). The norms and splits, put at nothing as lying in VectorE's slack, cost 3.1 more, as holds on them sit on chains that TensorE waits for too. In all 6.4 of 9.3 us held, 69%, reached TensorE as idle time. The 10 us that the forecast put on VectorE came right by two errors: not 26 operations at 0.4 us but 12 at 0.78. In the run without the wide weighing 11.6 us of the median come back; 9.1 at equal clock. This is rival (c)'s mechanism at a fifth to a third of its price; it was priced at 33 us and given 0.10. The rule in "SBUF — State Buffer", "Who interferes with whom", of the Trainium skill, that the two exclude each other for the whole of an operation, is what the single rows show (1.30 beside 1.30). The row of eight quarters goes beyond it (2.50 us beside instructions of 0.47), and there the measurement decides. The sum by the rule needed a count of how many meet.
- *The start* (+1) was +3.7, and +2.9 in the other execution: six routing operations ahead of the split (1.5 us), 1.4 us of slip in the groups ahead, and in the execution shown 0.8 us more, with more time at half clock. The slip was in the due times that the change moved by tenths, and I looked only at the order near the first chunk.
- *The end* (-1.5) was -5.0. TensorE was busy 4.0 us less there and idle 1.0 us less, with nearly the same work, and the granted clock went from 0.80 to 0.95. Runs of the other kernels whose clock behind the mixture was 0.95 took 67.6 to 68.5 us there, those at 0.80 to 0.91 took 71.2 to 74.6. The filled kernel, with the changed kernel's steps there, took 72.8 us at 0.85, near the 73.1 of the kernel before at 0.80. So most of the 5 us, perhaps all, goes with the clock, and that the chain is shorter isn't shown. Why this kernel fell less often there wasn't tested.
- *Three router batches* (0, -3 to +3): by themselves they show nothing; together with the new due times they bring 0.6 to 2.3 us at equal clocks, within the bounds.
- *Rivals.* (a), 288 us, is what a free weighing would have given and more (284.87), and the weighing is not free. (b) did not occur: no wait for GpSimd's queue, neither at the pairs nor at the inverse roots. (d) is refuted, and its price (308) is what one half measured (309.12). (e) did not occur: 113 GB/s were moved in the mixture.

## What to carry to other kernels

When work moves to an idle engine, price what it does to the engine that it holds up, and follow each lengthened operation to whoever waits for it; slack as a mean over a stretch says nothing of a dense chain in it. A forecast that sums to the right number can hold two wrong terms: cut both traces at the same events and compare term by term. Where one wide instruction must run beside such a chain, two shorter ones let the other engine in between, but more of them, issued back to back, need not. A part of a sum that you keep as it was can change as well: the first products became cheaper once nothing stood between them.

## What the runs showed of the hardware that was not expected

- Eight GpSimd instructions in a row held one VectorE operation for 2.50 us instead of 0.22, through several of their ends; pairs of halves let it in after 0.80 at most in the routing.
- The time of one program follows the granted clock from run to run: 293.42 us at 0.953 to 297.81 at 0.931 for the changed kernel on one chip, about 2 us for a hundredth. With the GpSimd load in the old kernel the clock in the mixture was 0.89 instead of 0.97, with 9.1 us more of TensorE's busy time and 2.4 us more of idle; how the load brings the clock down is open.
- The best version measured is the changed kernel with its weighing in halves: 294.87 us, 1.6 to 2.0 us under the changed kernel by medians, 2.5 to 4.4 at equal clocks, with intervals that overlap.
